# Five relations instead of four weighed ahead of the sum over the edges, and all up-projection products in the front stage

**Profile.** One profiled execution on the slowest core, in us unless ns is written; L12 is line 12 of the kernel. 1 busy time (PEld: TensorE's weight loads), 2 busy tenths in 40 slices (PEclk: granted clock), 3 DMA queues, 4 the chain that ended last, 5 costly groups with the idle time before them and its releaser, 6 DMA issues.

```text
span 3736.5 us, 55488 instructions
## 1 busy us (share of the span) xinstructions
PE 3432.8 (92%) x22753; PEld 2793.1 (75%) x22753; DVE 1971.6 (53%) x4346; ACT 886.5 (24%) x1314; POOL 1344.5 (36%) x1093
## 2 busy tenths in 40 slices
PE   5899168999999999999999699999999999999988
PEld 4665057898899899977778596677777777777787
DVE  7864175432433454455454677777664444444467
ACT  0111023111211221211111573423222222222224
POOL 2677625566455267667767213000000000000021
PEclk8999579999999999999999899999999999999999
DMA  8698884543644455555454547344232222222233
GB/s 282 165 256 250 235 272 116 159 121 80 181 120 113 136 162 163 173 160 169 152 156 134 207 159 254 137 145 145 86 110 79 80 79 80 79 80 69 69 102 106
DMA packets 260445, 543.87 MB, mean 146 GB/s; under 512 B 94128, under 2 KB 117317, under 8 KB 258172
## 3 DMA queue, kind: packets, MB, share of 16 engines
q1 hardware_dynamic: 124376, 385.26, 29.6%
q0 software_dynamic: 79424, 52.83, 9.3%
q10 hardware_dynamic: 56390, 102.24, 7.6%
HBM read 362.91 MB, written 177.27 MB: 145 GB/s over the span
## 4 chain that ended last, share of the span: by engine, by line
PE 66%; POOL 10%; DMA 10%; DVE 8%; issue 6%; ACT 1%; SPq 0%; POOLq 0%; DVEq 0%; ACTq 0%
PE ps L417 44%; PE ps L766 15%; DMA EM<-ee,adr 6%; POOL EM L2348 3%; POOL gr L2358 3%; POOL gl L2358 3%; PE ps L507 3%; PE ps L422 2%; DVE eqj L927 1%; DVE eqj L924 1%; DMA slab<-T 1%; DMA T<-cnt,adr 1%; PE ps L431 1%; POOL T L2309 1%; DVE yy L1567 1%
## 5 line engine op out<-in xcount | busy, mean ns | idle before, releaser
L766 PE MATMUL ps<-mh,whl 128*128 128x384 f16 (+5 forms) x2560 | 530.1, 301 | 20.1 <-DVE gs L1555 14.4
L417 PE MATMUL ps<-wb,xh 128*128 128x256 f16 (+1 forms) x2560 | 427.3, 274 | 9.2 <-DVE xl L1167 6.2
L2398 POOL TENSOR_TENSOR graw<-graw,rsb 128x1280 f32<-128x1280 f32 (+1 forms) x2 | 5.7, 2828 | 1166.9 <-DMA graw<-GD 1166.9
L2309 POOL DMA_INDIRECT TR<-cnt,adr x167 | 271.1, 1624 | 338.0 <-DMA TR<-cnt,adr 319.2
L766 PE MATMUL ps<-ml,whl 128*128 128x384 f16 (+5 forms) x1280 | 383.9, 300 | 0.0
L766 PEld LDWEIGHTS ps<-mh,whl 128*128 128x128 f16 (+1 forms) x2560 | 290.5, 117 | 92.6 <-issue 14.5
L417 PE MATMUL ps<-a,yy 128*128 128x384 f16 (+4 forms) x2560 | 344.3, 297 | 7.6 <-DVE yy L1567 6.2
L417 PE MATMUL ps<-wb,xl 128*128 128x256 f16 (+1 forms) x1280 | 350.1, 273 | 0.0
L417 PE MATMUL ps<-a,xhb 128*128 128x384 f16 (+5 forms) x1280 | 341.1, 296 | 0.0
L417 PE MATMUL ps<-a,xob 128*128 128x384 f16 (+5 forms) x1280 | 339.8, 296 | 0.0
L417 PEld LDWEIGHTS ps<-a,yy 128*128 128x128 f16 (+1 forms) x2560 | 249.5, 98 | 101.8 <-DVE yy L1567 6.5
(11 more groups left out here) (340 smaller groups left out, 6970.6 us busy)
## 6 DMA issues: line engine op xcount, KB each, us to landing
TR<-zero_w SPq DMA_DIRECT2D x80, 625.0 KB, 4.6
wraw<-in_L_gnn_weight SPq DMA_DIRECT2D x64, 512.0 KB, 3.3
EM<-neg ACTq DMA_DIRECT2D x40, 625.0 KB, 3.5
ar<-TR SPq DMA_DIRECT2D x72, 320.0 KB
eb<-EM SPq DMA_DIRECT2D x9, 2500.0 KB, 9.7
ar<-TR SPq DMA_DIRECT2D x72, 305.0 KB
UD<-ue ACTq DMA_DIRECT2D x72, 256.0 KB, 3.4
uu<-UD SPq DMA_DIRECT2D x36, 512.0 KB, 6.7
```

The lines of the kernel that those rows point to most:

```text
L417: i = pe.matmul(ap, l, r, start=(q == 0), stop=(q == len(pairs) - 1))
L766: ins = pe.matmul(ps[:, 0:cn], l, r, start=(q == 0), stop=(q == len(pairs) - 1))
L2309: return pool.indirect_dma_start(out=flat, out_offset=bass.IndirectOffsetOnAxis(ap=adr[:, n, t:t + 1], axis=0), in_=cnt[:, n, t:t + 1], in ...
```

**Old kernel.**

| what | value |
| --- | --- |
| time, median of 3 | 3734.06 us (3726.92 to 3736.04) |
| the profiled execution: time, span | 3738.26 us, 3736.5 us |
| granted TensorE clock, mean | 0.96 |
| TensorE busy | 3432.8 us (92%) |
| VectorE, ScalarE, GpSimd busy | 1971.6, 886.5, 1344.5 us |
| DMA, mean | 146 GB/s, 543.87 MB |

**Computes.**

```python
def _layer2(x, edge_index, rms_w, W_down, Wl, Wr, att, W_up):
    x = x * jax.lax.rsqrt(mean(x ** 2) + EPS) * rms_w @ W_down
    xl, xr = (x @ Wl).reshape(n, 4, 64), (x @ Wr).reshape(n, 4, 64)
    msg = xl[src] + xr[dst]
    e = jnp.einsum('ehd,hd->eh', jnp.where(msg > 0, msg, 0.2 * msg), att)
    p = jnp.exp(e - segment_max(e, dst)[dst])
    alpha = p / (segment_sum(p, dst)[dst] + 1e-16)
    return segment_sum(alpha[..., None] * xl[src], dst).reshape(n, 256) @ W_up

def _rgcn(x, edge_index, edge_type, weight, root, bias):
    out = x @ root + bias
    for r in range(8):
        mask = (edge_type == r).astype(x.dtype)
        sums = segment_sum(x[src] * mask[:, None], dst)
        cnt = segment_sum(mask, dst)
        out = out + (sums / jnp.maximum(cnt, 1.0)[:, None]) @ weight[r]
    return out

x = _layernorm(x + _layer2(x, ...))
u = _rgcn(x, ...)
z = jnp.concatenate([u, x], axis=1) @ w_gate + b_gate
x = _layernorm(x + jnp.tanh(u) * z + x * (1.0 - z))
```

**Patch.** NBR, the number of relations weighed ahead of the sum over the edges, goes from 4 to 5; NFR, the number whose product with the up projection is made in the front stage, from 3 to 5. FOLD spreads those 80 slabs of the front (48 before) four to a step over steps 1 to 18 and the last eight to step 19. With NFR = NBR all groups of TALL have ten tiles. Sixteen pieces fewer are read for the largest weights of the other relations (NMX 64 to 48), one to a batch of edges. The rest follows from the constants.

```diff
--- before.py
+++ after.py
@@ -36,9 +36,9 @@
 TURN_D = (8, 9, 2, 3, 4, 5, 6, 7, 0, 1)
 HALVES = [(h, rel) for rel in range(NREL) for h in range(2)]
 
-NBR = 4
-
-NFR = 3
+NBR = 5
+
+NFR = 5
 
 YS = 56.0
 BH = 2 * NBR
@@ -53,7 +53,7 @@
 
 
 
-FOLD = [range(3 * n - 3, min(3 * n, 16 * NFR)) if n > 0 else range(0) for n in range(20)]
+FOLD = [range(4 * n - 4, 4 * n) if 0 < n < 19 else range(72, 16 * NFR) if n else range(0) for n in range(20)]
 
 TALL = [10 if g < 2 * NFR else 12 for g in range(BH)]
 
@@ -72,8 +72,7 @@
 
 
 
-PIECES = [list(range(b + min(max(b - 24, 0), NMX - LAST_B - 1), b + 1 + min(max(b - 23, 0), NMX - LAST_B - 1)))
-          for b in range(LAST_B + 1)]
+PIECES = [[b] if b < NMX else [] for b in range(LAST_B + 1)]
 
 
 
@@ -334,7 +333,7 @@
         wmx2 = at("wmx2", [128, NMX], F32, 16)
 
         isc = at("isc", [128, NREL], F32, 17)
-        rsx = at("rsx", [128, NBR, NT], F32, 17.25)
+        rsx = at("rsx", [128, NBR, NT], F32, 17.1875)
         sc = at("sc", [128, NREL], F32, 17.40625)
         smx = at("smx", [128, NREL + 1], F32, 17.4375)
         gl = [at(f"gl{i}", [EP, NB, 256], F32, O + 129 + NB * i) for i in range(NG)]
@@ -1363,8 +1362,6 @@
 
             for b, t0 in enumerate(range(0, ET, NB)):
                 a, m = b % NG, min(NB, ET - t0)
-                for j in PIECES[b][:-1]:
-                    largest(j)
                 zl_, zr_, to = gl[a][:, 0:m, :], gr[a][:, 0:m, :], ee[:, t0:t0 + m, :].rearrange("p m h -> p (m h)")
                 w.wait_ge(*rows_in[a](b))
                 dve.tensor_tensor(zl_, zl_, zr_, ALU.add).then_inc(*V.tick())
@@ -1389,7 +1386,8 @@
                 for q in range(16 * NBR):
                     if SPLIT_SLAB[q] == b:
                         low_slab(q)
-                largest(PIECES[b][-1])
+                for j in PIECES[b]:
+                    largest(j)
             w.wait_ge(*V.now())
             dve.tensor_reduce(out=smx[:, 0:NBR], in_=wmx[:, :].rearrange("p (r q) -> p r q", r=NBR), axis=AX.X,
                               op=ALU.max).then_inc(*V.tick())
@@ -2633,8 +2631,6 @@
                 load2(n)
             load_piece(0)
             for b in range(LAST_B + 1):
-                for j in PIECES[b][:-1]:
-                    load_piece(j + 1)
                 for n in range(6, 16):
                     if SPLIT2[n - 3] == b:
                         load2(n)
@@ -2644,7 +2640,8 @@
                 for q in range(6, 16 * NBR):
                     if SPLIT_SLAB[q - 6] == b:
                         load_slab(q)
-                load_piece(PIECES[b][-1] + 1)
+                for j in PIECES[b]:
+                    load_piece(j + 1)
 
 
             def load_logits(i):
```

**Effect.** Run time stayed within half a per cent, up by 0.48%.

The changed kernel takes 3755.35 us in the median of 12 executions (3747.24 to 3766.13), the kernel before 3737.93 us over 12 (3726.92 to 3753.38). The ratio is 1.0048 with a 95% interval of 1.0034 to 1.0062: slower by 18 us (13 to 23), which is the ratio applied to the time of before; the two medians differ by 17.4 us. The profiled execution took 3762.2 us with a span of 3760.5 us at a mean granted clock of 0.963 (before 0.960).

What follows compares the result with a forecast made beforehand. The prediction took TensorE's tiles to outlast the edges, a gapless TensorE to bound the last stage and indirect writes the front. 86 - 74 + 2 = 14 us on 3734 gave 3748, stated as 3746 us, range 3730 to 3763.

Steps and rivals of the forecast that it cites:

- Beside the edges: Stage of rows on TensorE beside the edges: 16 more PSUM tiles, 8 or 9 us vanish in slack, about 86 us added.
- without its tall groups: Stage of rows: it may lose fewer gaps with no tall groups, so 3746 us was said instead of 3748.
- The last stage: Last stage, TensorE without gaps: 101.9 us of weighing goes, 28 us of building rows comes, net gain 74 us.
- The front: Front stage: 192 more products, about 45 us, nearly hidden behind the indirect writes; 2 us allowed for 8 MB more traffic.
- The way to the other side: Stage of rows: five-row half groups free banks, no gaps, 5.5 us a tile, whole near 3710 us; chance of faster 0.08.

**Why the prediction was right, and where it was not.**

The measured outcome: 18 us slower (3755.35 against 3737.93 us, ratio 1.0048, 1.0034 to 1.0062). The forecast was 3746 us in a range of 3730 to 3763, with slower as the likeliest case (0.52, against 0.40 for the same); direction and range held. It stood on a time of before of 3734.06 us, a median of three; over 12 executions that time is 3737.93, so 4 of the 9 us by which the forecast missed lie in the base. The cause is that the two large effects of the fifth relation cancel, 74 us added beside the edges and 73 us saved in the last stage, and that the loads of the added folds (the products of weights and up projection in the front) delay the front by 20 us. That delay remains as the loss.

**Beside the edges.** The prediction was 16 more PSUM tiles of 24 products, about 86 us later after 8 or 9 us of slack. It took 74.3 us in the traces, from the first tile to the load of the logits (578.1 against 503.8). What was said to end the stage came out: before, the last indirect write of logits released that load; after, it was the store of the last tile of rows, and the logits were 76 us early. The slack was 6 us, near the 8 or 9 foreseen: TensorE's part of the stage grew by 80 us, the load moved by 74. What was off is those 80 us, where 89 to 94 had been added: 84 tiles took 493 us before, 5.87 us each, and 100 took 573 us, 5.73 each. Most of the difference in pace is TensorE's waits for ScalarE to empty PSUM banks, 19.1 us before and 11.7 after (from the view of the tile `sl`: us in total, times; before, then after):

```profile
ACT ue L2037: 19.1, 4
```

```profile
ACT ue L2035: 11.7, 3
```

The prediction took 2 us off for fewer gaps "without its tall groups". That the shape of the groups did it is not shown: the kernel before with nothing added but the folds, which has the same 84 tiles in the same tall groups, made a tile in 5.66 us, and its wait there was shorter than either:

```profile
ACT ue L2037: 5.1, 1
```

So the gaps of before belong to that execution at least in part, and the stage varies with them: in that kernel it took 487.5 us instead of 503.8 up to the load of the logits. The step is 74 to 91 us by which execution is taken as the base. With two thirds of the fifth relation's products in this stage left out and everything else kept, the load came 75.7 us earlier than in the changed kernel and the whole took 3691.18 us: TensorE's products there are on the path.

**The last stage.** The prediction was 101.9 us of weighing less and 28 us of building more, a gain of 74 us. It was 72.7 us in the traces (1578.9 against 1651.6 us from the load of the logits to the end). The two blocks that went away lasted 52.16 and 49.76 us, which leaves 29 us for everything that was added. Four traces with five relations have 1575.2 to 1581.0 us there, two with four relations have 1651.6 and 1655.0.

**The front.** Here the prediction was wrong, in the size of one term: "nearly hidden; I allow 2 us for 8 MB more of traffic beside those writes". The first load of T went from 429.9 to 450.4 us (the 434.5 that the prediction names is a later load of the same series; it moved as much). The reasoning looked at TensorE, whose folds end at 403, well before that load, and that part was right. But the loads of T wait for 167 indirect writes, each of which waits for the one before it to the same of three copies of T, and this series took longer: GpSimd waited 105.3 us for earlier writes instead of 91.5. With the added folds alone put into the kernel before, its load of T came at 451.1 us and the kernel was 14 us slower (ratio 1.0038, 1.0024 to 1.0052; 9 us by the medians). With the changed kernel's last 32 slab loads cut to one row each and all work of the folds kept, the load came at 432.8, GpSimd's waits for earlier writes were 88.5 us, and the kernel took 3741.58 us, 13 us less than the changed one by the ratios. Over the same 290 us GpSimd issued 137 writes at 230 GB/s, 129 at 258 GB/s with the folds' loads, and 137 at 238 GB/s with the thin ones.

The Trainium skill, in DMA: Bandwidth & Descriptors, section "Latency and other measured facts", says that a lighter HBM load means a smaller fixed cost of a DMA. The traces bear that out only in part. In the kernel before, a write to T landed after 4.7 us in the median from 140 to 240 us and after 3.2 us from 340 to 455 us, when the loads of the folds had ended; but in the changed kernel with only the 48 slabs of before folded in its front the median from 340 to 455 us was 5.0 us, at no more traffic (205 GB/s from 340 to 440 us, against 208).

**The way to the other side.** The prediction named a stage of rows without any gap, at 5.5 us a tile, as the way to 3710 us. It did not happen: the pace was 5.73 us, 0.14 us a tile less than before where 0.4 was needed, and TensorE still waited 11.7 us for banks.

By terms, in the traces: 2 foreseen and 20.5 measured in the front, 86 and 74.3 beside the edges, -74 and -72.7 at the end. The first two errors have opposite signs, 18 us too little and 12 too much. That the total came out 9 us from the forecast is in part luck.

**What to carry to other kernels.**

Work moved into the shadow of a chain of small dependent DMA writes is not free because its engine has idle time there: ask what its loads do to the waits between the writes. Here 8 MB of added slab loads cost about 18 us over 167 writes (450.4 against 432.8 us for the load behind them).

When an edit lengthens one stage and shortens another, write down for each what releases the next stage and how early the next to last releaser is. A stage with two nearly level ends (here 2084.8 us for the logits and, by an estimate from the last issue at 2076.8 and 2.3 us for such a store, 2079 for the last tile) gives added work little slack: 6 of the 80 us that TensorE's part grew by were hidden, and 74 came through.

**What the runs showed of the hardware.**

The granted TensorE clock rose in the front with the added folds, 0.96 instead of 0.89 over 140 to 430 us, where TensorE was busy for 263 instead of 226 us; it changed nothing in the length of the front, since the kernel with the thin loads had the same clock, 0.96, and its load of T at 432.8 us, near the 429.9 of before.

A series of dependent indirect writes of 128 values each was slowed by other traffic beside it: with 80 slab loads instead of 48 the mean over 290 us rose from 230 to 258 GB/s, and 129 writes were issued in that stretch instead of 137, 6% fewer. The mean rate alone does not tell the slowing: at 238 GB/s, with the added loads cut to one row, it was again 137, and within the kernel before 46 writes were issued in 100 us at 220 GB/s as well as at 262.
